# Causal attention block: who adds up the softmax row sums, and in which order two stages end

## The diff under test

VectorE, not GpSimd, adds the last full unit of each tile (in the last tile of the last item the last four full units): it starts its own sum with a copy at that unit and adds `sum_pool` only after d = 1, in an extra instruction. GpSimd's first add of a tile waits until VectorE has finished the tile before (it waited for d = 0 of it). The counts on which ScalarE and TensorE wait follow. SyncE's wait for the stores of Q, K and V moves from the end of `project_qkv` to the start of `attention`. In `project_and_ffn` SyncE issues the loads of attention tiles 2 and 3 ahead of `finish_last_o`. In the last item GpSimd's normalisations come 6 units after a tile's end instead of 10.

```diff
+    LATE_FULL = 4
+    def dve_adds(n, s):
+        t, j = units[s]
+        return j >= NB * t - (LATE_FULL if n == LAST_ITEM and t == TI - 1 else 1 if t else 0)
...
-                for e in range(2):                            # SyncE, end of project_qkv
-                    for s in range(STAGES):
-                        sp.wait_ge(stored[e][s], 16 * (tiles * HALF // STAGES) + 1)
...
+                for of_engine in lead["stored"]:              # SyncE, start of attention
+                    for of_stage in of_engine:
+                        sp.wait_ge(of_stage, lead["all_stored"])
...
-                    if d == 0 and t == 0:                     # VectorE, add_unit
+                    if j == first_dve(n, t) and (t == 0 or d < 0):
                         nc.vector.tensor_copy(sum_dve[t % 2][:], probs[s % PR][:]).then_inc(dve_added, 1)
                         return
-                    if d == 0:
-                        adds = sum(NB * q - 1 for q in range(1, t + 1))
-                        dve.wait_ge(pool_added, n * POOL_ADDS + adds + POOL_AHEAD)
+                    if j == first_dve(n, t):
+                        dve.wait_ge(pool_added, pool_done[n, t])
                         nc.vector.tensor_tensor(sum_dve[t % 2][:], sum_pool[:], probs[s % PR][:], ...
                         return
-                    dve.wait_ge(dve_added, n * DIAG + NB * t + d + NB)
+                    dve.wait_ge(dve_added, dve_before[n, s])
                     nc.vector.tensor_tensor(sum_dve[t % 2][:, :, off:], sum_dve[t % 2][:, :, off:], ...
+                    if d == 1 and first_dve(n, t) < NB * t:
+                        dve.wait_ge(dve_added, dve_before[n, s] + 1)
+                        dve.wait_ge(pool_added, pool_done[n, t])
+                        nc.vector.tensor_tensor(sum_dve[t % 2][:], sum_dve[t % 2][:], sum_pool[:], ALU.add
+                                                ).then_inc(dve_added, 1)
...
-                        if 1 <= j < NB * t:                   # GpSimd, item
+                        if j and not dve_adds(n, s):
                             pool.wait_ge(exp_done, n * U + s + 1 + 2)
                             if j == 1:
-                                pool.wait_ge(dve_added, n * DIAG + NB * (t - 1) + 1 + NB)
+                                pool.wait_ge(dve_added, sum_ready[n, t - 1])
...
-                        for late in late_tile(n, s - 10, previous):
+                        for late in late_tile(n, s - (10 if following else 6), previous):
                             normalise(*late)
...
-                finish_last_o()                               # SyncE, project_and_ffn
-                wait_apart(sp, o_lo_ready, PARTS, first_loaded[0], 16)
                 load_o(2, 0, slice(0, KC), o_loaded[0])
-                step(0, 0, True, True, False)
+                step(0, 0, True, False, False)
+                finish_last_o()
+                wait_apart(sp, x1_ready, 1 + 2, first_loaded[0], 16)
+                load_x(2, 0)
                 sp.wait_ge(tail["o_stored"], 16 * o_tiles + 1)
```

More of the change, by code:

```diff
@@ L30 @@
 EPS = 1e-5
+STAGES = 3
 LOADS = 2
@@ L123, in project_qkv @@
     BANKS = 4
-    STAGES = 3
     W_PARTS = 3 * hd // TILE
@@ L189, in project_qkv @@
         emptied = [sem("emptied_a"), sem("emptied_d")]
-        stored = [[sem(f"stored_{e}{i}") for i in range(STAGES)] for e in "ad"]
+        stored = lead["stored"]
         def sink(T, g):
@@ L257, in _ @@
                     tile(T, T % 2, T + 2 < tiles)
-                for e in range(2):
-                    for s in range(STAGES):
-                        sp.wait_ge(stored[e][s], 16 * (tiles * HALF // STAGES) + 1)
+                lead["all_stored"] = 16 * (tiles * HALF // STAGES) + 1
             @block.tensor
@@ L614, in attention, with first_dve @@
     ring_last = ring_order(False)[1]
-    POOL_ADDS = sum(NB * t - 1 for t in range(1, TI))
+    LATE_FULL = 4
+    def dve_adds(n, s):
+        t, j = units[s]
+        return j >= NB * t - (LATE_FULL if n == LAST_ITEM and t == TI - 1 else 1 if t else 0)
+    def first_dve(n, t):
+        return next(j for j in range(NB * (t + 1)) if dve_adds(n, starts_of[t] + j))
+    starts_of = {t: s for s, t in starts.items()}
+    freed, pool_done, dve_before, sum_pool_read, sum_ready = {}, {}, {}, {}, {}
+    pool_adds = dve_ops = 0
+    for n in range(2 * PAIRS):
+        for s, (t, j) in enumerate(units):
+            if dve_adds(n, s):
+                dve_before[n, s] = dve_ops
+                dve_ops += 1
+                freed[n, s] = ("dve", dve_ops)
+                full = first_dve(n, t) < NB * t
+                if full and j == NB * t + 1:
+                    dve_ops += 1
+                if t and (j == NB * t + 1 if full else j == NB * t):
+                    sum_pool_read[n, t] = dve_ops
+                sum_ready[n, t] = dve_ops
+            elif j:
+                pool_adds += 1
+                freed[n, s] = ("pool", pool_adds)
+                if j == 1:
+                    freed[n, s - 1] = ("pool", pool_adds)
+                pool_done[n, t] = pool_adds
     AHEAD = 2
     PR = 8
-    POOL_AHEAD = PR - NB
     LOS = 2 * TI
@@ L629, in attention @@
         sem = lambda name: ctx.enter_context(nc.semaphore("b_" + name))
+        tail["dve_ops"] = dve_ops
         split = [lead["split"], sb("split1", [P, 4, L], F32R)]
@@ L859, in denominators @@
                 def denominators(n, t, now, before):
-                    pe.wait_ge(dve_added, n * DIAG + NB * (t + 1) + NB)
+                    pe.wait_ge(dve_added, sum_ready[n, t])
                     ring_free(now, before)
@@ L913, in exponentials @@
                     act.wait_ge(pv_done, n * U + s + 1)
[L914 to L920, removed]
+                    if (n, s) >= (0, PR):
+                        adder, count = freed[(n, s - PR) if s >= PR else (n - 1, s - PR + U)]
+                        act.wait_ge(dve_added if adder == "dve" else pool_added, count)
                     nc.scalar.activation(probs[s % PR][:, :, off:], scores[s % 2][:, :, off:], ACT.Exp,
@@ L1007, in add_unit @@
                     d = j - NB * t
-                    off = d * P
+                    off = max(d, 0) * P
                     dve.wait_ge(exp_done, n * U + s + 1 + 2)
-                    if d == 0 and t == 0:
+                    if j == first_dve(n, t) and (t == 0 or d < 0):
                         nc.vector.tensor_copy(sum_dve[t % 2][:], probs[s % PR][:]).then_inc(dve_added, 1)
                         return
-                    if d == 0:
-                        adds = sum(NB * q - 1 for q in range(1, t + 1))
-                        dve.wait_ge(pool_added, n * POOL_ADDS + adds + POOL_AHEAD)
+                    if j == first_dve(n, t):
+                        dve.wait_ge(pool_added, pool_done[n, t])
                         nc.vector.tensor_tensor(sum_dve[t % 2][:], sum_pool[:], probs[s % PR][:],
@@ L1056, in item @@
                             take_rows(n + 1)
-                        if j >= NB * t:
+                        if dve_adds(n, s):
                             add_unit(n, s)
@@ L1064, in item @@
                             first_low(PART_SLOTS.index(s - 1))
-                dve.sem_inc(dve_added, NB)
                 for n in range(2 * PAIRS):
@@ L1080, in item @@
                     n = pair * 2 + u
-                    adds = 0
                     for s, (t, j) in enumerate(units):
-                        if 1 <= j < NB * t:
+                        if j and not dve_adds(n, s):
                             pool.wait_ge(exp_done, n * U + s + 1 + 2)
                             if j == 1:
-                                pool.wait_ge(dve_added, n * DIAG + NB * (t - 1) + 1 + NB)
+                                pool.wait_ge(dve_added, sum_ready[n, t - 1])
                                 first = probs[(s - 1) % PR][:]
                             else:
-                                pool.wait_ge(pool_added, n * POOL_ADDS + adds + POOL_AHEAD)
+                                pool.wait_ge(pool_added, freed[n, s - 1][1])
                                 first = sum_pool[:]
@@ L1094, in item @@
                                                     ).then_inc(pool_added, 1)
-                            adds += 1
                         if following and s in LO_SLOTS:
                             split_diff(pool, nc.gpsimd, n + 1, 1 - u, LO_SLOTS.index(s))
-                        for late in late_tile(n, s - 10, previous):
+                        for late in late_tile(n, s - (10 if following else 6), previous):
                             normalise(*late)
-                pool.sem_inc(pool_added, POOL_AHEAD)
                 pool.sem_inc(o_ready, 2)
@@ L1182, in project_and_ffn @@
         last_t = tiles // 2 - 1
-        DIAG_UNITS = NB * tiles // 2
         last_denom = y[1][:, 0:2, :].rearrange("p n c -> p (n c)")
@@ L1238, in _ @@
                 load_x(0, 0)
```

(11 more changed lines are left out.)

## What the kernel has to compute

```python
qkv = layernorm(x) @ W_qkv                       # 256 -> 3 * 1024
score = einsum('bihd,bjhd->bijh', q, k) / 8      # causal: only keys j <= i count
out = einsum('bijh,bjhd->bihd', softmax(score), v).reshape(b, l, 1024) @ W_out
x = x + out
x = x + layernorm(x) @ (W + up_aux @ (lora_up @ (lora_down @ down_aux))).T + b
```

## The kernel as it stood

| | |
|---|---|
| median of 3 runs | 1955.83 us (1955.82 to 1957.56) |
| the profiled execution | 1958.16 us; its span 1955.9 us, granted TensorE clock 0.987 |
| TensorE (PE) busy | 1839.4 us, 94% of the span |
| VectorE (DVE) busy | 1247.7 us, 64% |
| GpSimd (POOL) busy | 1073.3 us, 55% |
| ScalarE (ACT) busy | 806.6 us, 41% |
| PE busy between 330 and 1700 us (15 items) | 1310.93 of 1370 us |
| VectorE, full-width copy of `probs` (L1012) | 694 ns mean of 16 |
| GpSimd, full-width add into `sum_pool` (L1093) | 2385 ns mean of 288 |

### Profiler output for the unedited kernel

One profiled execution on the slowest core, in us unless ns is written; L12 is line 12 of the kernel. 1 busy time (PEld: TensorE's weight loads), 2 busy tenths in 40 slices (PEclk: granted clock), 3 DMA queues, 4 the chain that ended last, 5 costly groups with the idle time before them and its releaser, 6 DMA issues. The chain is left out here.

```text
span 1955.9 us, 34245 instructions
## 1 busy us (share of the span) xinstructions
PE 1839.4 (94%) x13464; PEld 1130.9 (58%) x13464; DVE 1247.7 (64%) x2024; ACT 806.6 (41%) x982; POOL 1073.3 (55%) x583
## 2 busy tenths in 40 slices
PE   7999998999999999999999999999999999997798
PEld 5877775555555555555555555555555555545697
DVE  5465643767676767667676767676767677632465
ACT  3222123444545454544545454545454545453121
POOL 1001002767586857667676767686867667575111
PEclk9999998999999999999999999999999999998899
DMA  5646445212121221212121212121221211031451
GB/s 204 227 175 227 162 167 173 66 45 66 50 66 56 59 66 45 66 45 78 54 73 37 77 39 72 45 69 47 66 72 45 66 45 50 18 117 47 172 194 54
DMA packets 150782, 171.33 MB, mean 88 GB/s; under 512 B 44618, under 2 KB 91744, under 8 KB 150624
## 3 DMA queue, kind: packets, MB, share of 16 engines
q1 hardware_dynamic: 150624, 169.15, 27.4%
HBM read 97.02 MB, written 71.57 MB: 86 GB/s over the span
## 5 line engine op out<-in xcount | busy, mean ns | idle before, releaser
L990 DVE TENSOR_REDUCE f_part_max<-b_ring 128x1 f32<-128x512 f32 (+3 forms) x1200 | 675.2, 604 | 323.6 <-PE b_ring L819 224.3
L921 ACT ACTIVATE b_probs<-b_scores 128x1024 f32<-128x1024 f32 (+3 forms) x640 | 567.5, 899 | 611.9 <-PE b_scores L791 357.6
L1093 POOL TENSOR_TENSOR b_sum_pool<-b_sum_pool,b_probs 128x1024 f32<-128x1024 f32 x288 | 687.0, 2385 | 61.6 <-ACT b_probs L921 31.3
L791 PE MATMUL b_scores<-f_split 64*128 64x512 f32 (+2 forms) x1920 | 269.6, 383 | 9.1 <-ACT b_probs L921 5.5
L791 PE MATMUL b_scores<-b_split 64*128 64x512 f32 (+2 forms) x1920 | 269.2, 382 | 2.8 <-ACT b_probs L921 2.6
L855 PE MATMUL b_o_acc<-b_probs,f_v_in 128*64 128x512 f32 (+3 forms) x1280 | 270.5, 544 | 0.0
L855 PE MATMUL b_o_acc<-b_probs,b_v_in 128*64 128x512 f32 (+3 forms) x1280 | 269.0, 541 | 0.0
L1093 POOL TENSOR_TENSOR b_sum_pool<-b_probs 128x1024 f32<-128x1024 f32 x48 | 116.0, 2417 | 264.0 <-ACT b_probs L921 264.0
L1023 DVE TENSOR_TENSOR g_sum_dve<-g_sum_dve,b_probs 128x768 f32<-128x768 f32 (+2 forms) x192 | 231.3, 1205 | 30.2 <-ACT b_probs L921 24.4
L791 PEld LDWEIGHTS b_scores<-b_split 64*128 64x128 f32 x1920 | 166.3, 186 | 50.5 <-issue 21.2
L791 PEld LDWEIGHTS b_scores<-f_split 64*128 64x128 f32 x1920 | 168.0, 187 | 45.8 <-issue 21.1
(11 more groups left out here) (135 smaller groups left out, 2250.4 us busy)
## 6 DMA issues: line engine op xcount, KB each, us to landing
f_raw<-k_t SPq DMA_DIRECT2D x32, 512.0 KB, 4.8
f_raw<-q_t SPq DMA_DIRECT2D x32, 512.0 KB, 5.6
g_recip<-r_t SPq DMA_DIRECT2D x128, 128.0 KB, 3.0
o_t<-g_o_norm SPq DMA_DIRECT2D x64, 256.0 KB, 2.0
q_t<-a_stage_a SPq DMA_DIRECT2D x32, 256.0 KB, 2.3
q_t<-a_stage_d SPq DMA_DIRECT2D x32, 256.0 KB, 2.1
k_t<-a_stage_a SPq DMA_DIRECT2D x32, 256.0 KB, 2.0
k_t<-a_stage_d SPq DMA_DIRECT2D x32, 256.0 KB, 2.0
```

What stands on the lines that cost most here:

```text
L791: last = nc.tensor.matmul(scores[s % 2][:, h, lo:TILE], lhs, b[u][head(h), queries], start=(term == 0), stop=(term == 3 and not diagonal))
L921: nc.scalar.activation(probs[s % PR][:, :, off:], scores[s % 2][:, :, off:], ACT.Exp, scale=scale).then_inc(exp_done, 1)
L990: nc.vector.tensor_reduce(part_max[:, h, ib, c:c + 1], rowwise[h][:, 0:width], AX.X, ALU.max).then_inc(chunk_reduced, 1)
L1093: nc.gpsimd.tensor_tensor(sum_pool[:], first, probs[s % PR][:], ALU.add).then_inc(pool_added, 1)
```

## Timing with the edit

New time over old: 0.9758, so faster.

The changed kernel took 1909.75 us (median of 4 runs, 1908.75 to 1910.15) against 1956.69 us (1955.82 to 1958.59) of the kernel before run beside it: a ratio of 0.9758, 95% interval 0.9741 to 0.9775. The profiled execution took 1910.15 us with a span of 1908.1 us, 47.8 us less than before. TensorE is busy for 1833.8 us, 96% of the span; VectorE for 1272.3 us, GpSimd for 972.8 us.

What follows compares the result with a forecast made beforehand. TensorE, busy for 94% of the span, was taken to bound the kernel, so only its standstill could return. Terms 20 + 8 + 12.5 + 4 + 2 = 46.5 us gave 1909 us, 8 in 10 between 1888 and 1930.

Steps and rivals of the forecast that it cites:

- The mechanism inside attention: At a tile's end VectorE's d = 3 add (2.34 us) seems held while GpSimd works; TensorE then waits 1.02 us for a bank.
- The term for attention: Inside attention, 20 of TensorE's 52.4 us of waits for VectorE's reductions return; tile 0 gives 1 us in each of 15 items.
- little net: Tiles 1 and 2: VectorE's copy (0.69 us) and extra add (1.22 us) about equal the 1.9 us that d = 3 gives back.
- The way to a slower kernel: Tiles 1 and 2: GpSimd's add holds VectorE's new copy, then extra add; 144 us new ring waits, about 2053 us; slower 0.04.
- TensorE's 14.23 us wait in the projection: Projection: loading tile 2 ahead of `finish_last_o` returns 12.5 us, the rest staying in splits by ScalarE and VectorE.
- The pause before the projection: Attention's end: TensorE began the projection 9.08 us after its last attention work; about 8 us return.
- GpSimd ends some 7 us sooner still; about 8 us return: Last tile: three more full units moved to VectorE let GpSimd end some 7 us sooner, returning about 8 us.
- The clock: Whole kernel: fewer long pauses should leave less time at the lower clock level, estimated at 4 us.
- The store wait moved to attention's start: Attention's start: the moved store wait gives 2 us.

## Review

### Why the time came out as forecast, though four terms did not

**The mechanism inside attention was right.** The forecast was that VectorE's last, narrow add of each tile (d = 3, 128x256) is held while GpSimd adds, and that TensorE pays for it through the ring of PSUM banks that VectorE's reductions free. With only GpSimd's wait changed the kernel before took 1927.97 us, 28.6 us less; the d = 3 adds fell from a mean of 1.82 to 0.42 us and TensorE's ring waits from 52.4 to 21.5 us. With the whole change except that wait the kernel took 1937.5 us, some 28 us more than with it. So the new wait of GpSimd, behind VectorE's last add of the tile before, is the main cause of the outcome: about 28 of 47 us. The Trainium skill says the same of these ports: by its page "SBUF — State Buffer" (section "Who interferes with whom") a VectorE instruction with two SBUF inputs contends with a GpSimd instruction that reads SBUF, and the order of issue decides which of the two blocks. The trace agrees: in the kernel before GpSimd's add began at 839.94 us and the held add of VectorE at 840.28; the held add ended at 842.62 us, 0.29 us behind GpSimd's (842.33 us), and alone it takes 0.42 us.

**The term for attention was too small: 20 us forecast, 29.3 measured.** Of the 20 us, tile 0 of each of 15 items was to give 1 us; the other 5 were not worked out. The step that failed is that for tiles 1 and 2 of an item "little net" was expected. In one item before and after, tile 0 gave its 1.02 us as forecast and tile 1 gave 0.1 us, but tile 2 gave 0.7 us. The forecast charged VectorE's new copy and extra add in full against TensorE. But VectorE still idles after the new copy, 0.49 us before its next reduction in tile 1 of that item and 0.31 us in tile 2, so part of the new work costs nothing. Why tile 2 gives more than tile 1 is not shown.

**The way to a slower kernel did not open.** It was that GpSimd's running add holds VectorE's new copy for 2.4 us, and then the extra add as well. The 64 copies took 0.87 us on average after the change (0.69 us before), 20 of them over 0.75 us and the longest 2.88 us; the 48 extra adds took 1.25 us, where 1.22 us is the time of one that nothing holds.

**The moved unit gave next to nothing in the items.** This is the last full unit of each tile, which VectorE adds in place of GpSimd. Without the new wait it changed the mean distance between items from 92.12 to 92.19 us (91.85 without one item of 96.54 us), with it from 90.06 to 89.97 us. It exchanges one kind of wait for another. With the new wait alone, GpSimd and the transfers of the denominators run late in some items, TensorE waits up to 3.1 us at once, and the distances jump between 88.9 and 92.5 us. With the moved unit they stay between 89.7 and 90.5 us, but VectorE has the copy and the extra add in every item.

**TensorE's 14.23 us wait in the projection, for the low part of attention tile 2, went as forecast:** 12.5 us were counted, 14.04 went (0.19 us is left), and with the order of the loads alone changed the kernel before took 1944.17 us, 9 to 16 us less by its interval. The projection as a whole is 13.55 us shorter.

**The pause before the projection gave less: 8 us forecast, 3.5 measured.** The failed step is "GpSimd ends some 7 us sooner still; about 8 us return". It took VectorE to be ready as soon as GpSimd is. GpSimd's sum of the last tile did come sooner: it was ready 4.9 us after TensorE's last attention work before, and 1.0 us ahead of it after. But VectorE's own full adds were held beside GpSimd's, two of them taking 6.57 us, and VectorE came to that sum only 3.5 us after it was ready. ScalarE's last exponential also waited 2.29 us for a buffer that GpSimd's last add freed, which put off TensorE's last attention work.

The pause is also a poor measure by itself. It was 9.08 and 5.48 us in two executions with the same attention code, and in the second TensorE had waited 2.50 us earlier instead, for the denominators of the tile before. With the whole change except GpSimd's new wait the pause was 1.63 us, after such a wait of 4.45 us. From VectorE's last copy of the row maxima to the projection's first product the same two executions took 93.46 and 92.64 us, the changed kernel 90.54 us, and the changed kernel with one unit moved there instead of four 93.84 us. So the units moved at the end are worth about 3 us.

**The clock gave next to nothing: 4 us forecast.** The forecast was that fewer long pauses leave less time at the lower of the two clock levels (1.2 and 2.4 GHz), and the step that failed is that this time comes back. There was less of it: from mean granted clocks of 0.987 over 1955.9 us and 0.991 over 1908.1 us, an estimate gives 51 us at the lower level before and 34 us after. But some 10 of these 17 us lay inside the 14.23 us wait, whose mean granted clock was 0.64 and in which TensorE did nothing; in the 3.5 us behind it TensorE worked at 0.52. From the end of that wait to the end of the kernel it took 115.4 us before and 115.5 after. Nor did the shorter pause ahead of the projection help: after a pause of 5.54 us the first 15 us of the projection ran at a mean granted clock of 0.81, after 9.08 us at 0.83, and from the projection's first product to the feed-forward of its first tile it took 32.14 us after and 31.76 before.

**The store wait moved to attention's start gave some 0.6 us, where 2 were forecast.** TensorE's pause there went from 3.54 to 1.82 us, and attention's first score came 1.4 us sooner. But TensorE's next wait, for an exponential that ScalarE makes only after splitting the newly loaded q, grew from 2.99 to 4.77 us, as SyncE issued the first of these loads only 0.15 us sooner. From the last product of the block before to the end of this second wait it took 11.84 us before and 11.25 after.

So the forecast 46.5 us and the measured 47 agree partly by luck: by stretches, attention gave 9 us more, the pause and the clock together 8.5 us less. By the parts run apart, GpSimd's new wait is worth about 28 us, the order of the loads 13 and the units moved at the end about 3.

### What to carry to other kernels

Where VectorE and GpSimd share a sum, look for short VectorE instructions with two SBUF operands that last several times their usual duration while GpSimd runs; having GpSimd wait for them returned most of what they cost here, as VectorE feeds the bounding engine. A queue whose program blocks on the end of one stage should issue the next stage's loads first. Before crediting a pause at a stage's end to a change, measure from a point well ahead of it: part of a pause can move into an earlier wait, or a shorter wait can come back in the next one.

### What the runs showed of the hardware

The hold goes both ways: a normalisation of GpSimd that usually lasts 1.27 us lasted 2.33 us where an add of VectorE had started 0.02 us before it. VectorE's full copy is held at times too: the median stayed at 0.69 us, but after the change 20 of 64 took over 0.75 us and the longest 2.88 us. Its reductions from PSUM are not held: at 512 columns they took 686 ns before and 685 ns after on average. By "SBUF — State Buffer" of the Trainium skill (same section), `tensor_reduce` never contends on this chip, and a copy can, where it runs in a two-port mode. The reductions' means agree; the copies' times fit, but no run shows in which mode they ran.
